# Plain f32 in place of two-part f32r in the FFN of a cross-attention block, a two-part residual, and wider sums over w1

**Profile.** The page is one execution under the profiler, slowest core; times in us unless marked ns, Lnnn a source line. Parts: engine busy times, 40 slices in busy tenths (PEclk is TensorE's granted clock), DMA queues, the critical chain, the costliest instruction groups (busy, mean ns, idle before and its releaser), DMA issues.

```text
span 52.0 us, 1096 instructions; the slowest of 8 cores (48.7 to 52.0 us)
## 1 busy us (share of the span) xinstructions
PE 44.4 (85%) x422; PEld 34.4 (66%) x422; DVE 27.7 (53%) x74; ACT 22.9 (44%) x42; POOL 23.2 (45%) x51
## 2 busy tenths in 40 slices
PE   1999629488999897999999999979989999999800
PEld 1434024173996576985869778858968999999600
DVE  3814026571299979799920503303796096967420
ACT  0640002403000689990829981029229578971000
POOL 5910505888688293069268960000797005050000
PEclk9999999999999999999999999999997559999999
DMA  0399778999984000000000000000000000000023
GB/s 0 44 308 194 186 183 248 336 325 366 323 321 170 17 0 0 13 0 0 0 0 6 13 0 0 0 0 0 13 6 0 0 0 0 0 0 0 0 100 102
DMA packets 2165, 4.25 MB, mean 82 GB/s; under 512 B 240, under 2 KB 1776, under 8 KB 1904
## 3 DMA queue, kind: packets, MB, share of 16 engines
q1 hardware_dynamic: 1872, 3.93, 24.5%
q10 hardware_dynamic: 288, 0.26, 2.5%
HBM read 3.93 MB, written 0.26 MB: 81 GB/s over the span
## 4 chain that ended last, share of the span: by engine, by line
PE 57%; DVE 11%; POOL 11%; issue 8%; DMA 7%; ACT 1%; POOLq 0%; DVEq 0%
PE bank L584 12%; PE bank L708 11%; PE bank L553 7%; DMA x_in<-x 7%; PE bank L723 6%; PE bank L572 6%; PE bank L538 4%; DVE part_max L431 4%; POOL rstd L239 3%; PE bank L613 3%; PE bank L669 2%; POOL v_ones L286 2%; DVE stats L401 2%; DVE y L527 2%; PE bank L694 1%
## 5 line engine op out<-in xcount | busy, mean ns | idle before, releaser
L431 DVE TRANSPOSE_TENSOR_REDUCE part_max<-bank 128x16 f32<-128x512 f32 (+2 forms) x12 | 6.2, 564 | 1.5 <-PE bank L560 1.5
L584 PE MATMUL bank<-v_ones,probs 128*64 128x68 f32 (+1 forms) x176 | 6.6, 229 | 0.0
L553 PEld LDWEIGHTS bank<-q_t,k_diag 64*128 64x128 f32 x80 | 5.6, 187 | 1.2 <-ACT q_t L351 0.7
L340 ACT ACTIVATE probs<-bank 128x512 f32<-128x512 f32 (+2 forms) x12 | 5.1, 500 | 2.7 <-PE bank L572 2.7
L584 PEld LDWEIGHTS bank<-v_ones,probs 128*64 128x64 f32 (+1 forms) x176 | 5.4, 127 | 1.3 <-issue 0.6
L553 PE MATMUL bank<-q_t,k_diag 64*128 64x160 f32 (+4 forms) x80 | 5.8, 279 | 0.5 <-issue 0.3
L534 PE MATMUL bank<-ones 128*128 128x512 f32 x6 | 5.0, 992 | 1.1 <-DVE ones L471 1.1
L351 ACT ACTIVATE k_t<-bank,second 128x320 f32<-128x320 f32 x2 | 1.1, 528 | 10.7 <-PE bank L538 10.7
L388 ACT ACTIVATE hid<-bank,second,alpha 128x256 f32<-128x256 f32 x8 | 4.3, 563 | 1.5 <-PE bank L708 1.5
L252 POOL COPY v_ones<-v_t 32x320 f32<-32x320 f32 x8 | 3.6, 446 | 2.3 <-DVE v_t L425 2.1
L345 ACT ACTIVATE sign<-w 128x1024 fp32r<-128x1024 f32 x4 | 4.3, 1063 | 0.0
(11 more groups left out here) (88 smaller groups left out, 89.0 us busy)
## 6 DMA issues: line engine op xcount, KB each, us to landing
w<-w_t SPq DMA_DIRECT2D x2, 1024.0 KB, 11.1
first<-ctx_wk SPq DMA_DIRECT2D x2, 224.0 KB, 4.8
x_in<-x ACTq DMA_DIRECT2D x2, 128.0 KB, 5.0
wv<-wv_t SPq DMA_DIRECT2D x2, 128.0 KB, 6.6
wo<-wo_t SPq DMA_DIRECT2D x1, 256.0 KB, 12.3
y_out<-y SPq DMA_DIRECT2D x2, 128.0 KB, 1.8
second<-wq_tables SPq DMA_DIRECT2D x1, 186.0 KB, 6.2
wk<-wk_t SPq DMA_DIRECT2D x1, 128.0 KB, 6.5
```

Of the source, the lines that this page charges most:

```text
L340: act.activation(probs[:, u, 2 * NQ * n + a:2 * NQ * n + b], score_bank(u, n)[:, a:b], ACT.Exp, scale=SCALE).then_inc(probs_ready, 1)
L431: own.mark(dve.tensor_reduce(top[:, (2 * NQ * n + a) // KB:(2 * NQ * n + b) // KB], score_bank(u, n)[:, a:b].rearrange("p (a b) -> p a b", ...
L553: pe.matmul(score_bank(u, n)[:, at + KB * i0:at + KB * i1], k_diag[rows, m, j, :], q_t[rows, m, KB * i0:KB * i1], start=(k == 0), stop=Fal ...
L584: return pe.matmul(to[q0 % P:q0 % P + width, at + ROW * side:at + ROW * (side + 1)], probs[:, u, slot + q0:slot + q0 + width], v_ones[:, u ...
```

**Starting point.**

| what | value |
|---|---|
| time, median of 3 runs | 53.86 us (53.7 to 54.21) |
| the profiled execution's own time | 54.0 us |
| its span on the slowest core (core 4) | 52.0 us |
| spans of the other cores | 48.7 to 51.4 us |
| mean granted TensorE clock | 0.966 or 0.967 on cores 1 to 4 and 6, 1.000 on cores 0, 5 and 7 |
| busy on the slowest core | PE 44.4, DVE 27.7, ACT 22.9, POOL 23.2 us |

**Task.**

```python
def _L0_xattn_ref(query, key, value, Wq, bq, Wk, bk, Wv, bv, Wo, bo):   # 16 heads of 16, window of 64 to each side
    ...
    return ctx @ Wo.T + bo

def _L0_ffn_ref(x, w1, b1, w2, b2):
    def _binarize(w):
        alpha = mean(abs(w), axis=1, keepdims=True)
        return alpha * sign(w)
    h = einsum('bsd,hd->bsh', x, _binarize(w1)) + b1
    h = gelu(h, approximate=False)
    return einsum('bsh,dh->bsd', h, _binarize(w2)) + b2

x = x + _L0_xattn_ref(_layernorm(x), ctx_1024, ctx_1024, ...)
x = x + _L0_ffn_ref(_layernorm(x), w1, b1, w2, b2)
```

**Modification.** The FFN's products take f32 operands as they are: one matmul in the program with n2_t or hid in place of two with the high and the low part, and the casts and subtractions that made the parts go. x + bo is split by VectorE into x_hi and x_lo and added by an f32r identity in two matmuls a tile. The turns of the second half of the attention and the residual's tiles are put in another order. total_size over w1 takes 256 columns of ones where it took one; alpha is read from one of the columns.

```diff
...
@@ -98,7 +93,7 @@
         wv = sb("wv", [P, C, C, P])
         wo = sb("wo", [P, C, D])
         w1, w2 = sb("w1", [P, C, F]), sb("w2", [P, FC, D])
-        sign1, sign2 = sb("sign1", [P, C, F], F32R), sb("sign2", [P, FC, D], F32R)
+        sign1, sign2 = sb("sign1", [P, C, F]), sb("sign2", [P, FC, D])
         abs1, abs2 = sb("abs1", [P, C, F]), sb("abs2", [P, FC * D])
         size1, size2 = sb("size1", [P, F]), sb("size2", [P, D])
         alpha1, alpha2 = sb("alpha1", [P, FC]), sb("alpha2", [P, C])
@@ -110,7 +105,7 @@
         b1 = second[:, C_BIAS + 4 * C:C_END]
         head_mask = second[:, C_HEAD:C_HEAD + HU]
         delta = second[:, C_DELTA:C_DELTA + KB]
-        ident = sb("ident", [P, P])
+        ident, ident_r = sb("ident", [P, P]), sb("ident_r", [P, P], F32R)
         quad_ones = sb("quad_ones", [P, P], F32R)
         key16 = sb("key16", [P, P], BF16)
         edge16 = sb("edge16", [P, len(EDGES) * KB], BF16)
@@ -119,6 +114,7 @@
         act_slot = sb("act_slot", [P, 1])
 
         x_in, x_bo = sb("x_in", [P, TT, D]), sb("x_bo", [P, TT, D])
+        x_hi, x_lo = sb("x_hi", [P, TT, D], F32R), sb("x_lo", [P, TT, D], F32R)
         stats1, mv1, rstd1 = sb("stats1", [P, TT, 6]), sb("mv1", [P, TT, 2]), sb("rstd1", [P, TT])
         norm1, norm1_t = sb("norm1", [P, TT, D]), sb("norm1_t", [P, C, NQ])
         q_t, k_t, v_t = sb("q_t", [P, C, NQ]), sb("k_t", [P, C, NK]), sb("v_t", [P, C, NK])
@@ -134,9 +130,7 @@
         x1, x1_b2, y = sb("x1", [P, TT, D]), sb("x1_b2", [P, C, NQ]), sb("y", [P, C, NQ])
         stats2, mv2, rstd2 = sb("stats2", [P, TT, 6]), sb("mv2", [P, TT, 2]), sb("rstd2", [P, TT])
         norm2 = sb("norm2", [P, TT, D])
-        n2_hi, n2_lo = sb("n2_hi", [P, C, NQ], F32R), sb("n2_lo", [P, C, NQ], F32R)
-        hid = sb("hid", [P, FC, NQ])
-        hid_hi, hid_lo = sb("hid_hi", [P, FC, NQ], F32R), sb("hid_lo", [P, FC, NQ], F32R)
+        n2_t, hid = sb("n2_t", [P, C, NQ]), sb("hid", [P, FC, NQ])
 
         x_loaded = [sem(f"x_loaded{t}") for t in range(TT)]
         first_loaded = [sem(f"first_loaded{c}") for c in range(C)]
...
@@ -185,12 +178,6 @@
             t, chunks, b = norm2_pieces[n]
             turned = bank[b][:, 0:P * len(chunks)].rearrange("p (c q) -> p c q", c=len(chunks))
             return turned, (slice(None), slice(chunks[0], chunks[-1] + 1), slice(P * t, P * (t + 1)))
-
-        def low_part(eng, lo, whole, hi):
-            return eng.tensor_tensor(lo, whole, hi.bitcast(F32), ALU.subtract)
-
-        def hid_low(eng, n):
-            return low_part(eng, hid_lo[:, n, :], hid[:, n, :], hid_hi[:, n, :])
 
         class Own:
 
@@ -322,9 +309,6 @@
             own.mark(pool.tensor_tensor(abs2[:, 0:2 * D], abs2[:, 0:2 * D], abs2[:, 2 * D:4 * D], ALU.add))
             own.wait()
             pool.tensor_tensor(size2[:, :], abs2[:, 0:D], abs2[:, D:2 * D], ALU.add).then_inc(size2_ready, 1)
-            for n in LO_ON_POOL:
-                pool.wait_ge(hid_hi_ready, n + 1)
-                hid_low(pool, n).then_inc(hid_lo_pool, 1)
 
         @block.scalar
         def _(act):
@@ -377,10 +361,10 @@
             signs(sign2[:, :, :], w2[:, :, :], 0, sign2_ready)
             act.wait_ge(stats2_ready, 1)
             act.activation(x1[:, 0, :], bank[proj_bank[0]][:, 0:D], ACT.Identity).then_inc(x1_act, 1)
-            for n in range(len(norm2_pieces)):
+            for n in range(len(norm2_pieces) - 1):
                 act.wait_ge(norm2_turned, n + 1)
                 turned, place = norm2_piece(n)
-                act.activation(n2_hi[place], turned, ACT.Identity).then_inc(n2_hi_ready, 1)
+                act.activation(n2_t[place], turned, ACT.Identity).then_inc(n2_t_act, 1)
             signs(sign2[:, :, :], w2[:, :, :], 1, sign2_ready)
             act.wait_ge(alpha1_ready, 1)
             for n in range(FC):
@@ -481,6 +465,8 @@
             dve.wait_ge(second_loaded, 16)
             key_blocks(range(HU - 1))
             turn_values(0)
+            dve.wait_ge(ident_ready, 1)
+            dve.tensor_copy(ident_r[:, :], ident[:, :]).then_inc(ident_r_ready, 1)
             dve.wait_ge(pads_ready, 1)
             pair_maxima(0)
             dve.wait_ge(q_made, 2)
@@ -491,6 +477,11 @@
                               ALU.bitwise_and).then_inc(abs1_ready, 1)
             pair_maxima(2)
             turn_values(1)
+            dve.wait_ge(x_bo_ready, 1)
+            own.mark(dve.tensor_copy(x_hi[:, :, :], x_bo[:, :, :]))
+            own.wait()
+            dve.tensor_tensor(x_lo[:, :, :], x_bo[:, :, :], x_hi[:, :, :].bitcast(F32),
+                              ALU.subtract).then_inc(x_split, 1)
             dve.wait_ge(context_made, 2)
             divide(0, 0, TT)
             for t in range(TT):
@@ -504,20 +495,12 @@
             for t in range(TT):
                 normalize(bank[proj_bank[t]][:, 0:D], mv2, rstd2, rstd2_ready, norm2, norm2_ready, t)
             dve.tensor_copy(x1[:, 1, :], bank[proj_bank[1]][:, 0:D]).then_inc(x1_dve, 1)
-            for n in range(len(norm2_pieces)):
-                dve.wait_ge(n2_hi_ready, n + 1)
-                turned, place = norm2_piece(n)
-                low_part(dve, n2_lo[place], turned, n2_hi[place]).then_inc(n2_lo_ready, 1)
+            dve.wait_ge(norm2_turned, len(norm2_pieces))
+            turned, place = norm2_piece(len(norm2_pieces) - 1)
+            dve.tensor_copy(n2_t[place], turned).then_inc(n2_t_dve, 1)
             dve.wait_ge(alpha1_made, 1)
             dve.tensor_scalar(alpha1[:, :], bank[alpha1_bank][:, 0:FC], 1.0 / D, None,
                               ALU.mult).then_inc(alpha1_ready, 1)
-            for n in range(FC):
-                dve.wait_ge(hid_ready, n + 1)
-                dve.tensor_copy(hid_hi[:, n, :], hid[:, n, :]).then_inc(hid_hi_ready, 1)
-                if n not in LO_ON_POOL:
-                    dve.wait_ge(hid_hi_ready, n + 1)
-                    hid_low(dve, n).then_inc(hid_lo_dve, 1)
-
             dve.wait_ge(alpha2_made, 1)
             own.mark(dve.tensor_scalar(alpha2[:, :], bank[alpha2_bank][:, 0:C], 1.0 / F, None, ALU.mult))
             own.wait()
@@ -609,14 +592,21 @@
                 if m == 1 or t == TT - 1:
                     ins.then_inc(attn_turned, 1)
 
+            def residual(t):
+                for n, half in enumerate((x_hi, x_lo)):
+                    pe.matmul(bank[proj_bank[t]][:, 0:D], ident_r[:, :], half[:, t, :], start=(n == 0), stop=False,
+                              skip_group_check=True)
+
             def attention_out(t, m):
                 ins = pe.matmul(bank[proj_bank[t]][:, 0:D], attn[:, m, P * t:P * (t + 1)], wo[:, m, :],
                                 start=False, stop=(m == C - 1), skip_group_check=True)
                 if m == C - 1:
                     ins.then_inc(proj_made, 1)
 
-            def total_size(size, b, n, made, last):
-                ins = pe.matmul(bank[b][:, n:n + 1], size[:, P * n:P * (n + 1)], ones[:, 0:1], start=True, stop=True)
+            def total_size(size, b, n, made, last, width):
+
+                ins = pe.matmul(bank[b][:, n:n + width], size[:, P * n:P * (n + 1)],
+                                part(ones[:, :], [0, -(-width // P)], [1, min(width, P)]), start=True, stop=True)
                 if n == last:
                     ins.then_inc(made, 1)
 
@@ -664,22 +654,22 @@
             turn_attention(0, 0)
             turn_attention(0, 1)
             context(3)
-            pe.wait_ge(x_bo_ready, 1)
-            for t in range(TT):
-                pe.matmul(bank[proj_bank[t]][:, 0:D], ident[:, :], x_bo[:, t, :], start=True, stop=False,
-                          skip_group_check=True)
+            pe.wait_ge(x_split, 1)
+            pe.wait_ge(ident_r_ready, 1)
             pe.wait_ge(wo_loaded, 16)
             pe.wait_ge(attn_ready, 1)
-            for t in range(TT):
-                attention_out(t, 0)
-            for t in range(TT):
-                turn_attention(1, t)
+            residual(0)
+            attention_out(0, 0)
+            turn_attention(1, 0)
+            residual(1)
+            turn_attention(1, 1)
+            attention_out(1, 0)
             for t in range(TT):
                 pe.wait_ge(attn_ready, 2 + t)
                 attention_out(t, 1)
             pe.wait_ge(size1_ready, 1)
             for n in range(FC):
-                total_size(size1, alpha1_bank, n, alpha1_made, FC - 1)
+                total_size(size1, alpha1_bank, n, alpha1_made, FC - 1, NQ)
 
             def turn_x1(t):
                 pe.wait_ge((x1_act, x1_dve)[t], 1)
@@ -698,44 +688,33 @@
                     turn_x1(0)
             turn_x1(1)
 
-            def hidden(n, halves=(0, 1)):
+            def hidden(n):
                 if n >= RING:
                     pe.wait_ge(hid_ready, n - RING + 1)
-                for h in halves:
-                    for c in range(C):
-                        if n == 0:
```

(48 more changed lines are left out.)

**Predicted.** TensorE was taken to bound the kernel from the end of attention to the last FFN product. The sum was 53.86 + 4.8 (FFN) + 0.4 (later FFN start) = 59.1 us, range 57.8 to 60.9.

**Effect.** The kernel now needs 9.0% more time.

| | before | after |
|---|---|---|
| time, median of 4 runs | 53.79 us (53.7 to 54.21) | 58.62 us (58.39 to 59.17) |
| ratio to before | | 1.090, 95% interval 1.080 to 1.099: slower |
| span of the slowest core of the profiled execution | 52.0 us (core 4) | 56.9 us (core 7) |
| cores of it whose mean granted clock is under 0.98 | 5 of 8 | none |

The account below looks back on a forecast made before the run.

Parts of the forecast that it names:

- The product price: FFN on TensorE: 32 plain f32 products at 0.43 us plus 0.35, 14.1 us in place of 9.31: +4.8 us.
- The casts and subtractions that go return nothing but the start-up: FFN operands: the work removed was hidden behind TensorE already, so only the start-up is saved; no separate size given.
- The start of the FFN: Ahead of the FFN: statistics about 0.8 us earlier, w1 sums 3.44 us instead of 1.84; FFN starts about 0.4 later.
- The clock: Sums over w1 and FFN: full columns probably keep it up, already in 14.1 us; otherwise 1.5 to 2 us more.
- The tail: After the last FFN product: the forecast sum holds no term for it.
- The other side: FFN: f32 with sign weights streams as fast as two f32r passes, clock stays up: 52.2 us; faster by over 1%, 0.02.

**Why the prediction was right, and where its terms were off.**

**The main cause.** The changed kernel takes 58.6 us in place of 53.8 because a plain f32 product of 256 columns costs TensorE 0.43 us, and the two f32r products that it replaces cost 0.24 us together. TensorE has no gap in the FFN (busy 14.50 of its 14.51 us), so 32 times the difference lands on the end. With the split FFN put back and all else as changed the kernel took 52.9 us, and its FFN 8.26 us from the first product to the end of the last; with plain f32 it is 14.51 us, both at the full clock. The direct difference is 6.25 us. Only 4.74 us show against the kernel before, whose FFN took 9.77 us on its slowest core, its first 3.6 us at a mean clock of 0.53: the clock that now stays up gives 1.5 us back.

The Trainium skill, page "FP8 and Floating Point Precision", section "TensorE Precision Notes", says that true FP32 makes four passes through the array. An estimate by it is 4 x 256 columns / 2.4 GHz = 0.427 us a product; the trace agrees, four instructions (two products) in 0.86 us.

**The product price (step of 4.8 us, 4.74 measured): right in kind, but two terms in it were mis-sized and cancel.** First, the FFN of after. The forecast took 0.43 us from plain f32 matmuls elsewhere in the kernel and gave the FFN 14.1 us; it took 14.51. The stream itself was as priced (24 instructions in 5.19 us), but the first 16 took 3.69 and the first 8 behind the small sums over w2 took 1.83 us: 0.231 and 0.229 us each where the others took 0.216. These two slower starts make 0.33 us, which the sum left out; nearly all the rest is the rounding of 0.43. The split FFN has the same two (16 in 2.13 us and 8 in 1.05, where the others took 0.119 each), so they fall out of the direct difference. Second, the FFN of before. The forecast said that 32 pairs and a small sum took 9.31 us, up to 48.72. That is where the chain of waits leaves TensorE, for the y of the first bank, and two pairs (0.46 us) follow it: all 32 pairs took 9.77 us. So the direct step is 14.51 - 9.77 = 4.74, and both sizes had been about 0.4 us too small.

**The casts and subtractions that go return nothing but the start-up: right, and the start-up returned nothing either.** VectorE's busy time fell by 4.1 us, while the FFN became longer; they had run beside TensorE. From the first turn of the normalized rows to the first FFN product it took 1.24 us with the split (38.17 to 39.41), and 1.24 us with plain f32 and one-column sums (37.15 to 38.39).

**The start of the FFN (step of +0.4 us): right in the sum, with its terms mis-sized.** Forecast were 0.8 us less to the statistics and 1.2 us more from there. Measured were 1.00 less and 1.35 more, together +0.35. In the first, the residual in four f32r instructions was priced at 0.48 us and took 0.67 (0.43 and 0.24) in place of 1.06. The closed wait for the turned attention (0.44 us) and the slower restart behind it (two instructions in 0.71 us, where two of the same kind take 0.43) gave back more than that lost. The forecast also called the 2.3 us ahead of the turns an idle gap: on TensorE only 0.18 us were idle, as the one-column sums filled 1.84 us and products with wo most of the rest. The wide sums do outlast the normalization: the normalized rows were ready at 37.55 us, TensorE came to them at 38.72.

**The clock (probably stays up): right, and now with its cause narrowed.** A core of an execution counts as one whose clock fell when its mean is under 0.98. In the changed kernel that was 1 of 32, in the kernel before 32 of 56. With 256-column sums alone in the kernel before it was none of 32, and the first 16 FFN instructions took 2.13 in place of 3.64 us: 1.5 us, where the forecast put 1.7. With only the FFN changed to plain f32 it was 23 of 32, and the kernel took 59.8 us, slower than with the whole change. All six cores of its profiled execution whose clock fell show the fall ahead of their first FFN product, one of them by 1.9 us. So the one-column sums are a part of what lets the clock fall, and the FFN's form is not what brings it about. They are not all of it: with one-column sums, but the residual in f32r and in the new order, it was 9 of 32. Which of the two, the shorter residual or the closed wait for the turned attention, makes this difference was not tried apart, nor whether the width of the new sums or their longer time keeps the clock up.

**The tail (taken as unchanged): right.** From the end of the last product to the end of the last y it is 0.59 us before (49.18 to 49.77) and 0.58 after (54.23 to 54.81). The total was forecast as 59.1 and measured as 58.62 us. In the spans the terms sum to 4.9 us (-1.00 + 1.35 + 4.74, and -0.19 for the rest) where 5.2 were forecast.

**The other side (plain f32 as fast as the pair): refuted** by every 0.86 us for four instructions (two products) in the chain of the changed kernel, beside 2.38 us for twenty f32r ones (ten pairs) before.

**What to carry to other kernels.**

With weights that need no splitting, such as signs, splitting the moving operand into two f32r parts made a matmul-bound stage 14.51 / 8.26 = 1.8 times as fast as plain f32, as long as another engine has room for the parts. Price such a change from rows of the same kernel at the same clock, and ask separately whether the old time holds a stretch at half the clock: here that hid 1.5 of 6.2 us. Where a chain leaves an engine for one of two outputs, look in the engine's own stream for the end of its work. Here one-column sums ahead of the FFN went with a clock that fell on 32 of 56 cores, and 256-column sums of equal result with one that fell on none of 32, at about the same time for the kernel (53.9 and 53.5 us). Wider sums are worth a try where a stage behind such small matmuls runs at half the clock.

**What the runs showed of the hardware that was not expected.**

- A TensorE that is busy nearly all the time can lose its clock: with only the FFN changed to plain f32, one core has PE busy at 0.50 us of 0.50 us in its one-column sums, and the granted clock was 0.73 and then 0.50 right behind them, with no idle time of TensorE over 0.35 us since the attention. The Trainium skill, page "TensorE: Matmul & The Clock Gate", section "What's actually happening", lists the 1.2 GHz state for an idle array. These rows differ from that: by busy time the array was not idle, and the clock fell to this state.
- Whether the clock falls varies from core to core and from one execution to the next of the same program: 0, 5, 3 and 1 of 8 cores in the four executions of the changed kernel with one-column sums.
